# Output biases of the second FFN: from TensorE products to sums on GpSimd, with new instruction orders

**Profile.** The page is one execution under the profiler, slowest core; times in us unless marked ns, Lnnn a source line. Parts: engine busy times, 40 slices in busy tenths (PEclk is TensorE's granted clock), DMA queues, the critical chain, the costliest instruction groups (busy, mean ns, idle before and its releaser), DMA issues.

```text
span 121.1 us, 2493 instructions; the slowest of 8 cores (120.5 to 121.1 us)
## 1 busy us (share of the span) xinstructions
PE 114.8 (95%) x887; PEld 105.9 (87%) x887; DVE 79.5 (66%) x345; ACT 73.7 (61%) x149; POOL 19.9 (16%) x41
## 2 busy tenths in 40 slices
PE   5996899999999999999999999999999999999990
PEld 2486789999999999999989999889988999999990
DVE  0416899999986748798894592886497004858172
ACT  4470461669999999999786685357746552223500
POOL 5220242583220200024220000040020000000000
PEclk9999999999999999999999999999999999999999
DMA  3699999820000000000000000000000000002002
GB/s 118 139 247 286 334 307 313 311 122 0 5 3 0 0 0 5 0 3 0 5 0 0 0 0 5 0 0 0 0 3 3 5 0 0 0 0 88 4 0 87
DMA packets 4428, 7.25 MB, mean 60 GB/s; under 512 B 448, under 2 KB 3776, under 8 KB 4160
## 3 DMA queue, kind: packets, MB, share of 16 engines
q1 hardware_dynamic: 4128, 6.83, 18.6%
q10 hardware_dynamic: 288, 0.26, 0.6%
HBM read 6.56 MB, written 0.52 MB: 59 GB/s over the span
## 4 chain that ended last, share of the span: by engine, by line
PE 84%; DMA 7%; DVE 5%; SPq 1%; issue 1%; DVEq 0%
PE wide_a L504 12%; PE wide_b L504 10%; PE up L350 10%; PE up L352 9%; PE up L351 9%; DMA adj_a<-in_adj 7%; PE wide_a L488 6%; PE wide_b L488 6%; PE wide_b L408 3%; PE wide_a L548 3%; PE wide_b L548 3%; DVE xs_b L1238 2%; PE wide_a L408 2%; PE wide_a L531 1%; PE up L472 1%; PE tr_a L370 1%
## 5 line engine op out<-in xcount | busy, mean ns | idle before, releaser
L853 ACT ACTIVATE hid<-up,later 128x256 f32<-128x256 f32 (+1 forms) x64 | 36.7, 579 | 22.5 <-PE up L352 20.6
L1238 DVE SCALAR_TENSOR_TENSOR xs_b<-wide_b,wsel_b,xs_b 128x128 f32<-128x128 f32 x30 | 8.5, 345 | 13.7 <-PE wide_b L504 13.7
L504 PEld LDWEIGHTS wide_a<-raw_dn,hid 128*128 128x128 f32 x128 | 16.1, 191 | 0.9
L504 PE MATMUL wide_a<-raw_dn,hid 128*128 128x128 f32 x128 | 16.4, 275 | 0.0
L504 PEld LDWEIGHTS wide_b<-raw_dn,hid 128*128 128x128 f32 x120 | 14.2, 192 | 0.4
L504 PE MATMUL wide_b<-raw_dn,hid 128*128 128x128 f32 x120 | 14.4, 275 | 0.0
L296 POOL TENSOR_TENSOR rstd_a<-var_a,half 128x2 f32<-128x2 f32 x8 | 5.7, 715 | 28.2 <-DVE var_a L1041 28.2
L296 POOL TENSOR_TENSOR rstd_b<-var_b,half 128x2 f32<-128x2 f32 x8 | 5.8, 721 | 27.7 <-DVE var_b L1041 27.7
L488 PE MATMUL wide_b<-raw_0dn,hid 128*128 128x128 f32 x64 | 9.3, 276 | 0.0
L488 PE MATMUL wide_a<-raw_0dn,hid 128*128 128x128 f32 x64 | 9.2, 278 | 0.0
L1238 DVE SCALAR_TENSOR_TENSOR xs_a<-wide_a,wsel_a,xs_a 128x128 f32<-128x128 f32 x32 | 9.0, 344 | 0.1
(11 more groups left out here) (255 smaller groups left out, 255.6 us busy)
## 6 DMA issues: line engine op xcount, KB each, us to landing
adj_a<-in_adj SPq DMA_DIRECT2D x2, 512.0 KB, 8.9
adj_b<-in_adj SPq DMA_DIRECT2D x2, 512.0 KB, 10.9
raw_up<-in_w1up SPq DMA_DIRECT2D x1, 1024.0 KB, 13.6
raw_dn<-in_w1dn SPq DMA_DIRECT2D x1, 1024.0 KB, 15.3
raw_0up<-in_w0up SPq DMA_DIRECT2D x1, 512.0 KB, 10.3
raw_0dn<-in_w0dn SPq DMA_DIRECT2D x1, 512.0 KB, 11.6
later<-in_later SPq DMA_DIRECT2D x1, 471.0 KB, 11.3
first<-in_first ACTq DMA_DIRECT2D x2, 128.0 KB, 3.6
```

Of the source, the lines that this page charges most:

```text
L504: return mm(summed_in(g, u // PER_E1, t), hid[:, n % HELD, at], raw_dn[:, u * D:(u + 1) * D], start=start, stop=stop, skip_group_check=True)
L853: act(hid[:, n % HELD, at], up[n % 2][:, at], func, bias=col(bias, u, u + 1), scale=sign).then_inc(hid_ok, 1)
L1238: last = v.scalar_tensor_tensor(xs[g][:, t], summed_in(g, e, t), wsel[g][:, t, e:e + 1], xs[g][:, t], ALU.mult, ALU.add)
```

**Timings so far.**

| | before |
|---|---|
| time, median of 3 runs | 123.17 us (122.97 to 123.51) |
| the profiled execution | 122.9 us, span 121.1 us |
| TensorE busy | 114.8 us (95%) |
| VectorE busy | 79.5 us (66%) |
| ScalarE busy | 73.7 us (61%) |
| GpSimd busy | 19.9 us (16%) |

**Reference program.**

```python
x = x + gnn0(layernorm(x), adj)     # relu([x, adj_norm @ x] @ W + bias)
x = x + ffn0(layernorm(x))          # top-1 of 32 experts, H = 32, relu
x = x + gnn1(layernorm(x), adj)     # sigmoid attention over the adjacency
x = x + ffn1(layernorm(x))          # top-2 of 8 experts, H = 256:

# ffn1, xn = layernorm(x) * gamma + beta, per graph 512 rows x 128
logits = xn @ Wr + br
w = softmax(top_k(logits, 2)); w_full = w scattered into 8 columns
for e in range(8):
    h = gelu(xn @ W1[e] + b1[e])
    y = y + (h @ W2[e] + b2[e]) * w_full[:, e]
```

**Modification.** The share transposes and the bias products leave TensorE, with the copy on ScalarE and the splitting on VectorE. A new load spreads the eight bias rows over all partitions. GpSimd multiplies each row by the share and sums over the experts, in 15 operations of 128x512 per graph; VectorE adds the result, now from SBUF and just ahead of the last expert. The tile `warm` shrinks to 128 columns and is set by VectorE, and the warm-up products go from 13 to 7, with 4 more ahead of the first gather. The orders of all engines are new in many places.

```diff
-        b21 = sb("b21", [P, D], BF16)
+        b21_rows = sb("b21_rows", [P, E1, D])
-        wrest = both("wrest", [P, 2, NT, E1])
-        w3, w3_t = both("w3", [P, NT, P], BF16), both("w3_t", [P, N], BF16)
+        bias1, bpart = both("bias1", [P, NT, D]), both("bpart", [P, NT, D])
...
+            lo, hi = LATER["b21"]
+            load(eng, b21_rows[:, :, :], later_d[0:E1, lo:hi].unsqueeze(0).to_broadcast([P, E1, D]), b21_in)
...
+            def bias_sums(g, e):
+
+                need("b21_in", b21_in, 16)
+                need(f"weights_ok{g}", weights_ok[g], 1)
+                if e:
+                    need(f"bias_step{g}", bias_step[g], e)
+                row = b21_rows[:, e].unsqueeze(1).to_broadcast([P, NT, D])
+                share = wsel[g][:, :, e:e + 1].to_broadcast([P, NT, D])
+                if e == 0:
+                    last = eng.tensor_tensor(bias1[g][:, :, :], row, share, ALU.mult)
+                else:
+                    eng.tensor_tensor(bpart[g][:, :, :], row, share, ALU.mult).then_inc(bias_part[g], 1)
+                    eng.wait_ge(bias_part[g], e)
+                    last = eng.tensor_tensor(bias1[g][:, :, :], bias1[g][:, :, :], bpart[g][:, :, :], ALU.add)
+                last.then_inc(bias_ok[g] if e == E1 - 1 else bias_step[g], 1)
...
-            bias_parts("b21", b21)
             inv_std(1, B, 0)
+            inv_std(2, A, 0)
             inv_std(1, B, 1)
-            inv_std(2, A, 0)
             inv_std(2, A, 1)
             inv_std(3, A, 0)
             inv_std(3, A, 1)
             inv_std(2, B, 0)
             ratio(A)
+            bias_sums(A, 0)
             inv_std(2, B, 1)
+            bias_sums(A, 1)
...
+            bias_sums(A, 5)
             inv_std(3, B, 0)
             inv_std(3, B, 1)
+            bias_sums(A, 6)
             ratio(B)
+            bias_sums(A, 7)
+            bias_sums(B, 0)
...
+            bias_sums(B, 7)
...
-                    mm(up[i % 2][:, :], warm[:, 0:P], warm[:, :], start=True, stop=True)
+                    mm(up[i % 2][:, :], warm[:, :], warm[:, 0:1].to_broadcast([P, BANK]), start=True, stop=True)
...
-            def turn_weights1(g):
-            def bias_products(g):
...
-            eng.wait_ge(pool_set, 1)
-            keep_warm(13)
+            eng.wait_ge(warm_ok, 1)
+            keep_warm(7)
             turn(0, A, 0)
+            centre_own()
             centre_near()
             turn(0, A, 1)
-            centre_own()
             project0(A, 0)
             project0(A, 1)
             project_own(A)
+            keep_warm(4)
             gather0(A, 0)
             turn(0, B, 0)
+            turn(0, B, 1)
             project0(B, 0)
-            turn(0, B, 1)
             gather0(A, 1)
             project0(B, 1)
+            project_own(B)
             turn(1, A, 0)
-            project_own(B)
+            gather0(B, 0)
             route0(A, 0)
-            gather0(B, 0)
...
-            turn_weights1(A)
-            bias_products(A)
-            turn_weights1(B)
-            bias_products(B)
...
-                eng.wait_ge(bias_ps[g], 1)
+                eng.wait_ge(bias_ok[g], 1)
-                step(v.tensor_tensor(xs[g][:, :, :], tr[g][:, :].rearrange("p (t d) -> p t d", t=NT), xs[g][:, :, :],
-                                     ALU.add))
+                step(v.tensor_tensor(xs[g][:, :, :], bias1[g][:, :, :], xs[g][:, :, :], ALU.add))
...
+            v.memset(warm[:, :], 0.0).then_inc(warm_ok, 1)
             layer_stats(0, A, 0)
             layer_stats(0, A, 1)
             own(A)
+            layer_stats(0, B, 0)
+            layer_stats(0, B, 1)
+            aggregated(A, 0)
             narrow_identity()
-            layer_stats(0, B, 0)
-            aggregated(A, 0)
             layer_stats(1, A, 0)
-            layer_stats(0, B, 1)
...
             accumulate(B, 5)
             accumulate(B, 6)
+            add_biases(B)
             accumulate(B, 7, range(0, HT))
             accumulate(B, 7, range(HT, NT))
```

More of the change, by code:

```diff
@@ L117, in build @@
         wg0 = sb("wg0", [P, 2 * D])
-        warm = sb("warm", [P, BANK], BF16)
+        warm = sb("warm", [P, P], BF16)
         table = sb("table", [P, 1])
@@ L188, in build @@
         pool_set, scores_ps, scores_ok = (sem(n) for n in ("pool_set", "scores_ps", "scores_ok"))
+        warm_ok = sem("warm_ok")
         numbers_ok, masks_ok, ident_b_ok, first_choice, first_choice_ps, first_choice_ok = (
@@ L206, in build @@
         lg1_ps, gap_ok, pow_ok = sems("lg1_ps"), sems("gap_ok"), sems("pow_ok")
-        w3_ok, w3_ps, w3_t_ok, bias_ps, res_ok = (
-            sems("w3_ok"), sems("w3_ps"), sems("w3_t_ok"), sems("bias_ps"), sems("res_ok"))
+        weights_ok, bias_ok, res_ok, bias_step = sems("weights_ok"), sems("bias_ok"), sems("res_ok"), sems("bias_step")
+        bias_part = sems("bias_part")
+        b21_in = sem("b21_in")
         far_ok, up_ps, hid_ok, down_ps = (sem(n) for n in (
@@ L212, in build @@
         vector_step, pool_step = sem("vector_step"), sem("pool_step")
-        BIASES_DONE = 12
-        POOL_SET = 7
+        BIASES_DONE = 6
+        POOL_SET = 4
         def part_of(n):
@@ L281, in _ @@
         def _(eng):
-            eng.memset(warm[:, :], 0.0).then_inc(pool_set, 1)
             eng.memset(half[:, :], -0.5).then_inc(pool_set, 1)
@@ L286, in _ @@
                 eng.memset(vals[g][:, :, D:D + 1], 1.0).then_inc(pool_set, 1)
-            for g in range(G):
-                eng.memset(w3[g][:, :, :], 0.0).then_inc(pool_set, 1)
             eng.wait_ge(pool_set, POOL_SET)
@@ L324, in _ @@
             inv_std(0, B, 0)
+            inv_std(0, B, 1)
             inv_std(1, A, 0)
-            inv_std(0, B, 1)
             inv_std(1, A, 1)
             bias_parts("b20", b20)
-            bias_parts("b21", b21)
             inv_std(1, B, 0)
+            inv_std(2, A, 0)
             inv_std(1, B, 1)
-            inv_std(2, A, 0)
             inv_std(2, A, 1)
@@ L337, in _ @@
             ratio(A)
+            bias_sums(A, 0)
             inv_std(2, B, 1)
+            bias_sums(A, 1)
+            bias_sums(A, 2)
+            bias_sums(A, 3)
+            bias_sums(A, 4)
+            bias_sums(A, 5)
             inv_std(3, B, 0)
             inv_std(3, B, 1)
+            bias_sums(A, 6)
             ratio(B)
+            bias_sums(A, 7)
+            bias_sums(B, 0)
+            bias_sums(B, 1)
+            bias_sums(B, 2)
+            bias_sums(B, 3)
+            bias_sums(B, 4)
+            bias_sums(B, 5)
+            bias_sums(B, 6)
+            bias_sums(B, 7)
         @block.tensor
@@ L463, in up_products @@
                 elif n >= FAR_FIRST - 2:
-                    mm(up[n % 2][:, HALF[1]], warm[:, 0:P], warm[:, 0:HN], start=False, stop=True, skip_group_check=True)
+                    mm(up[n % 2][:, HALF[1]], warm[:, :], warm[:, 0:1].to_broadcast([P, HN]), start=False, stop=True,
+                       skip_group_check=True)
             def take_out(n):
@@ L480, in down0 @@
                 if u == C0N - 1:
-                    need("pool_step", pool_step, BIASES_DONE // 2)
+                    need("pool_step", pool_step, BIASES_DONE)
                     if (g, h) == (A, 0):
@@ L599, in _ @@
             take_out(0)
-            up_products(1)
+            score_weights()
             take_out(1)
@@ L605, in _ @@
             up_products(3)
+            down0(0)
             take_out(3)
-            down0(0)
             up_products(4)
+            down0(1)
+            turn_choice0(A, 1)
             take_out(4)
             up_products(5)
-            score_weights()
-            turn_choice0(A, 1)
             take_out(5)
+            down0(2)
             up_products(6)
             take_out(6)
-            down0(1)
             up_products(7)
-            down0(2)
             take_out(7)
             down0(3)
-            up_products(8)
             down0(4)
             down0(5)
+            up_products(8)
             up_products(9)
             down0(6)
-            up_products(10)
             down0(7)
             turn(1, B, 0)
+            up_products(10)
             up_products(11)
             down0(8)
+            down0(9)
+            down0(10)
             up_products(12)
+            up_products(13)
             route0(B, 0)
-            down0(9)
-            up_products(13)
-            down0(10)
             down0(11)
@@ L643, in _ @@
             down0(15)
+            turn(2, A, 0)
+            up_products(16)
             turn(1, B, 1)
-            up_products(16)
             up_products(17)
-            route0(B, 1)
-            turn(2, A, 0)
+            project1(A, 0)
             down0(16)
@@ L651, in _ @@
             down0(17)
+            route0(B, 1)
+            turn(2, A, 1)
             up_products(19)
-            turn(2, A, 1)
-            project1(A, 0)
+            up_products(20)
             project1(A, 1)
-            up_products(20)
+            down0(18)
+            first_score(A)
```

(203 more changed lines are left out.)

1 line of the change is left out of this document (added).

**Outcome.** New time over old: 1.0421, so slower.

The changed kernel took 128.83 us (median of 4 runs, 128.29 to 133.2; the 133.2 is a disturbed run and is left out of the ratio) against 123.3 us for the kernel before: ratio 1.0421, 95% interval 1.0362 to 1.0479. It is 5.5 us slower where 1.0 us less was forecast.

What follows compares the result with a forecast made beforehand. The prediction took TensorE, busy 95% of the span, to bound the kernel; 0.88 + 0.2 - 0.1 = 1.0 us off 123.17 gave about 122.2 us, range 121.4 to 123.5.

Steps and rivals of the forecast that it cites:

- GpSimd's sums stay off the path by about 2 us: Bias sums on GpSimd: 15 operations of 1.4 us per graph; graph B's ends near 113.5 us, its addition starting at 115.85.
- The way to the slower side: GpSimd operations of 1.75 us each end B's sum near 118 us, delaying the last addition: about 124.2 us; slower given 0.14.
- The bias addition fits just ahead of the last expert: Graph B's end on VectorE: the 0.69 us addition fits from 115.85, before the wait until 116.51; about 0.1 us may show.
- Fewer warm-up products give nothing by themselves: At TensorE's start: warm-up products end at 5.8 us and the adjacency DMA holds the gather until 10.26, so no gain.
- The 0.88 us of transposes and products taken from TensorE: Share transposes and bias products of both graphs: four groups at 0.22 us each, all on the path, 0.88 us off.
- The 0.2 us that were to come from closing two short waits: New orders in graph B's turn can close TensorE's waits of 0.47 and 0.19 us; a third counted, 0.2 us off.

**Why the prediction was wrong.**

The main cause of the slowdown is that GpSimd's sums hold up VectorE. Without the sums and their additions the changed kernel took 123.39 us in place of 128.83, and the kernel before, in its own orders with only the sums and their load added, took 126.14 us in place of 123.24.

- **"GpSimd's sums stay off the path by about 2 us": this step failed.** It asked only whether GpSimd is done in time. It was, even earlier than thought: one operation of 128x512 took 1.05 or 1.27 us where 1.4 was estimated, and graph B's sum was ready at 114 us, 8 us ahead of its use. What was not asked is what GpSimd does to the engine beside it. While a GpSimd operation of the sum runs, a normalisation on VectorE, or an operation there on two tiles in SBUF, waits for its end: two normalisations took 2.40 us in place of 0.60, four attention products 5.15 in place of 2.8, a 32-column product 1.03 in place of 0.19. Operations on one tile in PSUM and one in SBUF kept their times, and so did the statistics (0.49 us for two) and a reciprocal (0.18), which read one tile in SBUF. Each inverse deviation comes from GpSimd. Where the next instruction there is a part of the sum, it starts just as VectorE begins the normalisation that was waiting: at 65.13 and at 85.50 us the two collided. The pair at 84.64 us, beside which GpSimd computed another inverse deviation (0.72 us on two columns) and no part of the sum, kept its 0.60. TensorE lost 1.61, 1.05 and 1.58 us to these, 4.2 in all.

  When the same sums were cut into operations of 0.40 and 0.46 us, the two normalisations fell to 0.77 us: the wait is for the whole instruction in progress. The Trainium skill, "SBUF — State Buffer", section "SBUF: two separate sides", says this: the port pair that VectorE and GpSimd share is "an exclusive lock, not a bandwidth split", held for the whole instruction; a VectorE operation in a two-port mode contends, and one with two SBUF inputs does so against a GpSimd operation that reads SBUF. The traces here agree, with the numbers above (which mode the normalisation ran in they do not show), and show both directions: GpSimd's own operations went from 1.05 and 1.26 us to 1.38 and 1.60 during the attention products.

  The order counts too: the sums alone, beside the kernel before, cost 2.9 us, while in the new orders sums and additions cost 5.1. The difference of 2.2 us is near the stall of 1.61 us, which is absent there because GpSimd computes that inverse deviation ahead of the first sum, and the 0.76 us that the end grew; this is an estimate from these numbers.

- **The way to the slower side had the wrong direction.** It let VectorE's traffic slow GpSimd until its sum came too late, at 124.2 us. The interference was real but the other engine paid, and the time was 128.83.

- **"The bias addition fits just ahead of the last expert": this failed too.** It took the accumulation at 114.72 us for that of expert 6 and put the addition in the gap of 0.66 us behind it. That row was expert 5; the row at 116.51, six operations in one, already held expert 6 and half of expert 7 with no gap. The addition (0.69 us) stands in series: from TensorE's last product to VectorE's last addition 1.40 us now, 0.64 before. A grouped row has to be counted out against the order of the program.

- **"Fewer warm-up products give nothing by themselves": this failed.** They do not gain, but they cost. Seven products take 3.17 us and end at 4.2 us. On some cores the products behind them ran at half the rate: 2.07 us for eight projections against 1.16, with the gather begun at up to 12.85 us where the adjacency had allowed 10.3. With 13 products, in the kernel before and in the changed one with and without its sums, all eight cores ran the projections in 1.16 us. Which cores stay slow is open. It does not follow from the wait for the first load: with 7 products and the first normalisation of graph A moved forward, a core that waited 1.75 us ran its projections in 1.16 us, and one that waited 0.29 us in 2.07. The time is that of the slowest core. With 13 products the complete changed kernel took 127.79 us, 1.0 less (0.8 when each is set against the kernel before in its own session), and the cores' spans drew together from 124.0 to 126.5 to 125.3 to 126.1. The granted clock shows it on one core only (core 2 of the changed kernel: 0.68 from 6 to 9 us and 0.75 from 9 to 12, where the projections took 1.88 us); elsewhere, with 2.07 us, it reads 1.00 and only the durations tell. The Trainium skill, "TensorE: Matmul & The Clock Gate", section "Part 1: The HAM clock gate", has TensorE start at 1.2 GHz and rise to 2.4 with sustained work; the projections' doubled time agrees with the lower level.

- **The 0.88 us of transposes and products taken from TensorE was sized rightly**, but only 0.3 us shows: without sums and additions and with 13 warm-up products the kernel took 122.68 us against 123.01. From hidden unit block 15 of the up products to TensorE's last product the slowest core of that run took 80.19 us (36.83 to 117.02), that of the kernel before 81.06 (36.07 to 117.13): 0.87 less. The part ahead of block 15 became 0.76 us longer. Its first gather began at 10.68 us against 10.26, right behind the four warm-up products that the change adds there; these took 0.87 us (9.81 to 10.68), and the prediction gave them no price. It let the adjacency hold the gather until 10.26, as on the core it read; two other cores of the kernel before began at 9.79 and 9.91 us without such a wait. No run leaves these four products out, so their cost is an estimate, and the rest of the 0.76 us stays open. Exchanging one pair of steps on VectorE there, in the complete changed kernel, moved the wait and not the time (128.84 us). The 0.2 us that were to come from closing two short waits did not come: one went from 0.47 to 0.26 us, the other from 0.19 to 0.79.

With 13 warm-up products in both, the sums and additions cost 127.79 - 122.68 = 5.1 us and the rest of the change gains 0.3; the 7 products cost 0.8 to 1.0 us more.

**What to carry to other kernels.**

Before work is moved to GpSimd, ask not only whether GpSimd has time but which VectorE operations of the kind that waited here (normalisations, and operations on two tiles in SBUF) stand on the path meanwhile; each single one may wait for a whole GpSimd instruction (here 1.0 to 1.3 us). If the work must be there, keep its instructions short and keep waited-for GpSimd steps ahead of it, and weigh what the cutting adds (here 3.2 us per expert against 2.3). Read the first real products on every core before warm-up products are taken away: with 13 all eight cores ran them at the full rate, with 7 only some, and the slowest core sets the time.

**What was not expected of the hardware.**

- With the sums cut into short operations, TensorE's granted clock fell to its lower level after one wait of 2.0 us on two cores of eight (on core 0 to 0.50 of full, that is 1.2 of 2.4 GHz, from 84 to 87 us, in which 11 products ran against 23 in the next 3 us). The six others had the same wait and stayed at 1.00; what decides is open. The changed kernel's three stalls of 1.0 to 1.6 us left it at 1.00 on its slowest core until TensorE's work was done. The kernel before, whose longest wait was 1.4 us, showed it at 0.998 or more on all cores.
- A VectorE operation of 32 columns, 0.19 us alone, took 0.97 to 1.03 us when it met a GpSimd operation of 128x512: the cost goes by the length of the other engine's instruction and not by the victim's size.
- Seven warm-up products in place of thirteen spread the cores' first gathers over 4 us (8.89 to 12.85) in the run without the sums, with 1.00 in the granted clock's column on the slowest core.
